# Mamba stage of a vision tower: the causal convolution moved from VectorE to TensorE, with u and z in one bank

**Profiler page.** One profiled execution on the slowest core, in us unless ns is written; L12 is line 12 of the kernel. 1 busy time (PEld: TensorE's weight loads), 2 busy tenths in 40 slices (PEclk: granted clock), 3 DMA queues, 4 the chain that ended last, 5 costly groups with the idle time before them and its releaser, 6 DMA issues. The chain is left out here.

```text
span 1028.4 us, 17129 instructions; the slowest of 8 cores (1015.5 to 1028.4 us)
## 1 busy us (share of the span) xinstructions
PE 789.0 (77%) x5386; PEld 690.4 (67%) x5386; DVE 741.2 (72%) x1709; ACT 550.7 (54%) x1690; POOL 402.9 (39%) x409
## 2 busy tenths in 40 slices
PE   3755778678588898788888878888887888878856
PEld 2655667567477787677777767777776777767734
DVE  1363314231289988999999989998999999999951
ACT  2132231323366766666666756666766676665631
POOL 1000000010045654555555555565555565555540
PEclk9857857565668967988888888988898998888985
DMA  7303234100000110101011010101201011000010
GB/s 172 84 1 108 64 82 112 55 1 1 1 1 1 56 57 1 56 1 56 2 56 40 17 56 2 56 1 56 57 1 56 1 57 52 5 1 1 2 31 8
DMA packets 17267, 37.69 MB, mean 37 GB/s; under 512 B 4407, under 2 KB 11088, under 8 KB 16952
## 3 DMA queue, kind: packets, MB, share of 16 engines
q1 hardware_dynamic: 17176, 36.59, 13.0%
HBM read 36.47 MB, written 0.11 MB: 36 GB/s over the span
## 5 line engine op out<-in xcount | busy, mean ns | idle before, releaser
L1815 POOL TENSOR_TENSOR m_hid<-m_hid,m_rows 128x432 f32<-128x432 f32 x256 | 281.5, 1100 | 331.9 <-DVE m_hid L1828 324.3
L1852 PE MATMUL ps<-m_hid,ident 128*128 128x216 f32 x1024 | 295.6, 433 | 45.4 <-POOL m_hid L1815 42.4
L1828 DVE TENSOR_TENSOR_SCAN m_hid<-m_decay,ps 128x432 f32<-128x432 f32 x256 | 268.4, 1048 | 16.3 <-ACT m_decay L1776 4.2
L1852 PEld LDWEIGHTS ps<-m_hid,ident 128*128 128x128 f32 x1024 | 220.6, 235 | 71.5 <-POOL m_hid L1815 62.8
L1751 ACT ACTIVATE m_decay<-m_dt,m_a_neg 128x70 f32<-128x70 f32 x768 | 196.8, 339 | 68.0 <-DVE m_dt L1688 68.0
L1795 DVE TENSOR_TENSOR ps<-m_dtu,ps 128x432 f32<-128x432 f32 x256 | 155.2, 606 | 7.0 <-issue 0.4
L1764 POOL TENSOR_TENSOR m_exponent<-m_dt,m_a_neg 128x432 f32<-128x432 f32 x128 | 115.1, 919 | 0.0
L1701 PEld LDWEIGHTS ps<-m_parts,m_pick 96*128 96x128 bf16 x1024 | 61.2, 108 | 50.9 <-issue 44.3
L1701 PE MATMUL ps<-m_parts,m_pick 96*128 96x72 bf16 x1024 | 69.4, 208 | 33.8 <-ACT m_rows L1735 29.1
L1776 ACT ACTIVATE m_decay<-m_exponent 128x420 f32<-128x420 f32 x128 | 69.0, 541 | 0.3 <-POOL m_exponent L1764 0.3
L269 POOL MEMSET at_v<- 72x408 f32 x3 | 1.3, 435 | 149.1 <-POOLq L128 149.1
(11 more groups left out here) (278 smaller groups left out, 1195.2 us busy)
## 6 DMA issues: line engine op xcount, KB each, us to landing
m_w_in<-in_m_w_in SPq DMA_DIRECT2D x16, 576.0 KB
m_w_scan<-in_m_w_scan SPq DMA_DIRECT2D x16, 313.5 KB
m_w_mid<-in_m_w_mid SPq DMA_DIRECT2D x16, 223.5 KB
m_diag_d<-in_m_diag_d SPq DMA_DIRECT2D x16, 192.0 KB
moe_w<-in_moe_w SPq DMA_DIRECT2D x2, 1344.0 KB, 10.6
f_w<-in_f_w SPq DMA_DIRECT2D x4, 576.0 KB, 6.5
m_w_dt<-in_m_w_dt SPq DMA_DIRECT2D x16, 73.5 KB
f_w<-in_f_w SPq DMA_DIRECT2D x2, 384.0 KB
```

The source lines that it names most:

```text
L1815: pool.tensor_tensor(mine, mine, spread(rows[:, s % 2, r, :]), ALU.mult).then_inc(sem["pool_read"], 1)
L1828: dve.tensor_tensor_scan(unit_of(hid, s, unit).rearrange("p n j t -> p (n j t)"), unit_of(decay, s, unit).rearrange("p n j t -> p (n j t)" ...
L1852: last = pe.matmul(ps[:, Y_BANK, :JW], ident[:, :], hid[:, s % 2, n, :, :].rearrange("p j t -> p (j t)"), start=False, stop=unit == SUM_OR ...
```

**Old kernel.**

- time, median of 3: 1029.02 us (1026.67 to 1034.53)
- the profiled execution: 1030.13 us, span of its slowest core 1028.4 us
- span of all cores: 1015.5 to 1028.4 us
- busy share of the span: PE 77%, PEld 67%, DVE 72%, ACT 54%, POOL 39%
- mean granted TensorE clock, core 0: 0.798 of full speed
- instructions: 17129

**Task.**

```python
def causal_conv(u, w, b):            # depthwise, K = 4 taps
    uc = jnp.swapaxes(u, 1, 2)
    y = lax.conv_general_dilated(uc, w, (1,), [(K - 1, 0)], dimension_numbers=('NCH', 'OIH', 'NCH'), feature_group_count=I)
    return jnp.swapaxes(y + b[None, :, None], 1, 2)

def mamba_layer(x, p):
    in_w, cw, cb, xp_w, dtw, dtb, a_log, dp, ow, nw = p
    h = rmsnorm(x, nw)
    xz = jnp.einsum('blh,ch->blc', h, in_w)
    u, z = jnp.split(xz, 2, axis=-1)
    u = jax.nn.silu(causal_conv(u, cw, cb))
    proj = jnp.einsum('bli,ci->blc', u, xp_w)
    dt_r, Bm, Cm = (proj[..., :R], proj[..., R:R + N], proj[..., R + N:])
    dt = jax.nn.softplus(jnp.einsum('blr,ir->bli', dt_r, dtw) + dtb)
    A = -jnp.exp(a_log)
    y = selective_scan(u, dt, A, Bm, Cm, dp)   # h = exp(dt A) h + (dt u) B;  y = sum_n h C + D u
    y = y * jax.nn.silu(z)
    return x + jnp.einsum('bli,hi->blh', y, ow)
```

**Modification.** Norm: x is multiplied by the norm's weight and factor on VectorE before both projections, in two instructions, and the scaling of the input weights on ScalarE goes away. u: it is projected from that x into the bank of dt, and ScalarE copies it to SBUF. Convolution: TensorE adds a bias product of 216 columns and twelve products with diagonal 128 x 128 weights, and these diagonals are a new load of 768 KB per layer. u and z then stand side by side in one bank, and the clip, the three sigmoid steps and the product with the sigmoid are one instruction of 432 columns each instead of two of 216; VectorE's list has the clip and the product one right after the other. The drive has two banks instead of one, the rows of B and C share two banks instead of three, the weights have two slots instead of three, and part of the series of dt lies in PSUM. All four lists of calls are new. The diff, cut to its core:

```diff
-SLOTS = 3
+SLOTS = 2
...
             for name in ("m_w_in", "m_w_mid", "m_w_scan", "m_diag_d"):
                 sp.dma_start(held[name][:, layer % SLOTS, :, :], a[name][layer]).then_inc(got, 16)
             sp.dma_start(held["m_w_dt"][:, layer % SLOTS, :], a["m_w_dt"][layer]).then_inc(got, 16)
+            sp.dma_start(held["m_diag_c"][:, layer % SLOTS, :, :, :], a["m_diag_c"][layer]).then_inc(got, 16)
...
-            U_BANK, DT_BANK, D_RING, Y_BANK, A_BANK, DRIVE_BANK, OUT_BANK = 0, 1, (2, 3), 4, 5, 6, 7
-            Z_BANK = DT_BANK
+            TAP_ORDER = tuple((j, back) for j in range(JC) for back in range(4))
+            FILLS = 2 * -(-UNITS // ROWS_PER_BANK)
+            UZ_BANK, DT_BANK, ROW_RING, Y_BANK, DRIVE_RING, OUT_BANK = 0, 1, (2, 3), 4, (5, 6), 7
...
+                def scale_x(dve, s):
+                    if not there(s):
+                        return
+                    if s == 0:
+                        dve.wait_ge(sem["norm_got"], 16)
+                    if s >= 2:
+                        dve.wait_ge(sem["convolved"], s - 1)
+                    dve.wait_ge(sem["rstd_made"], s + 1)
+                    for k in range(KC):
+                        last = dve.scalar_tensor_tensor(hn[:, s % 2, k, :], x[:, k, cols(s)], w_norm[:, s // GROUPS, k:k + 1], mean_of(), ALU.mult, ALU.mult)
+                    last.then_inc(sem["normed"], 1)
+                def in_proj(pe, s, place, first_col):
+                    for k in range(KC):
+                        last = pe.matmul(place, w_in[:, slot(s), k, first_col:first_col + 128], hn[:, s % 2, k, :], start=k == 0, stop=k == KC - 1)
+                    return last
+                def u_proj(pe, s):
+                    if not there(s):
+                        return
+                    pe.wait_ge(sem["normed"], s + 1)
+                    weights_there(pe, s)
                     if s:
...
-                def fold_norm(act, layer):
-                    if layer >= LAYERS:
-                        return
-                    if layer == 0:
-                        act.wait_ge(sem["norm_got"], 16)
-                    weights_there(act, layer * GROUPS)
-                    for k in range(KC):
-                        last = act.activation(w_in[:, layer % SLOTS, k, :], w_in[:, layer % SLOTS, k, :], ACT.Copy,
-                                              scale=w_norm[:, layer, k:k + 1])
-                    last.then_inc(sem["folded"], 1)
...
+                        in_proj(pe, s, chunk(UZ_BANK, JC + j), DI + j * 128)
+                def copy_u(act, s):
+                    if not there(s):
+                        return
+                    act.wait_ge(sem["u_made"], s + 1)
                     if s:
+                        act.wait_ge(sem["convolved"], s)
+                    act.activation(us[:, :, :], three(DT_BANK), ACT.Copy).then_inc(sem["u_copied"], 1)
+                def conv_u(pe, s):
+                    if not there(s):
+                        return
+                    pe.wait_ge(sem["u_copied"], s + 1)
+                    if s == 0:
+                        pe.wait_ge(sem["bias_got"], 32)
+                    pe.matmul(ps[:, UZ_BANK, :JW], conv_b[:, s // GROUPS, :], chunk_of[:, :], start=True, stop=False, skip_group_check=True)
+                    for j, back in TAP_ORDER:
+                        last = pe.matmul(images(conv(j))[:, :, back:], diag_c[:, slot(s), j, 3 - back, :], images(us[:, j, :])[:, :, :N - back],
+                                         start=False, stop=(j, back) == TAP_ORDER[-1], skip_group_check=True)
+                    last.then_inc(sem["convolved"], 1)
+                def clip(dve, s):
+                    if not there(s):
+                        return
+                    dve.wait_ge(sem["convolved"], s + 1)
                     if s:
                         dve.wait_ge(sem["u_ready"], s)
...
+                    dve.tensor_scalar(sig[:, :], ps[:, UZ_BANK, :2 * JW], -LOG_RANGE, None, ALU.max).then_inc(sem["clipped"], 1)
+                def sigmoid(act, s):
+                    if not there(s):
+                        return
+                    act.wait_ge(sem["clipped"], s + 1)
+                    act.activation(sig[:, :], sig[:, :], ACT.Exp, scale=-1.0).then_inc(sem["sig_steps"], 1)
+                    act.wait_ge(sem["sig_steps"], 2 * s + 1)
+                    act.activation(sig[:, :], sig[:, :], ACT.Ln, bias=1.0).then_inc(sem["sig_steps"], 1)
+                    act.wait_ge(sem["sig_steps"], 2 * s + 2)
+                    act.activation(sig[:, :], sig[:, :], ACT.Exp, scale=-1.0).then_inc(sem["sig_made"], 1)
+                def silu(dve, s):
+                    if not there(s):
+                        return
+                    dve.wait_ge(sem["sig_made"], s + 1)
                     if s >= 2:
                         dve.wait_ge(sem["y_summed"], UNITS * (s - 2) + 1)
...
                     pe.wait_ge(sem["split4"], s + 1)
+                    if kind:
+                        if s or f > 1:
+                            before, fills_ago = (s, which - 1) if which else (s - 1, FILLS // 2 - 1)
+                            pe.wait_ge(sem["driven"], UNITS * before + min(UNITS, (fills_ago + 1) * ROWS_PER_BANK))
+                    elif s or f:
+                        pe.wait_ge(sem["rows_copied"], (s * FILLS + f) // 2)
+                    places = [state + ST * kind for group in units_of(which) for state in range(ST)[states(group)]]
+                    for at, place in enumerate(places):
+                        last = pe.matmul(ps[:, row_bank(s, f), at * W:(at + 1) * W], pick[:, place, :], parts[:, s % 2, :], start=True, stop=True)
+                    last.then_inc(sem["filled"], 1)
...
+                def driven(unit):
+                    return ps[:, DRIVE_RING[unit % 2], :STATES_PER_UNIT * JW]
+                def row_of_dve(s, unit):
+                    at = unit % ROWS_PER_BANK * UW
+                    return spread(ps[:, row_bank(s, 2 * (unit // ROWS_PER_BANK)), at:at + UW])
+                def drive(dve, s, unit):
+                    if not there(s):
+                        return
+                    if s or unit >= 2:
+                        dve.wait_ge(sem["scanned"], UNITS * s + unit - 1)
+                    dve.wait_ge(sem["filled"], FILLS * s + 2 * (unit // ROWS_PER_BANK) + 1)
                     dve.wait_ge(sem["dtu_made"], s + 1)
-                    dve.tensor_tensor(driven(), every_state(dtu[:, s % 2, :, :]), row_of_dve(s, r),
-                                      ALU.mult).then_inc(sem["row_used"], 1)
...
-                            exponents(pool, s - 3, 6)
-                            exponents(pool, s - 3, 7)
-                            read_pool(pool, s - 3, 2)
-                            read_pool(pool, s - 3, 3)
-                            read_pool(pool, s - 3, 4)
-                            read_pool(pool, s - 3, 5)
-                            read_pool(pool, s - 3, 6)
-                            read_pool(pool, s - 3, 7)
-                            read_pool(pool, s - 2, 0)
-                            exponents(pool, s - 2, 4)
+                        for s in range(4, STEPS + 5):
+                            read_pool(pool, s - 5, 6)
+                            read_pool(pool, s - 5, 7)
+                            exponents(pool, s - 4, 4)
+                            exponents(pool, s - 4, 5)
+                            read_pool(pool, s - 4, 0)
+                            read_pool(pool, s - 4, 1)
+                            read_pool(pool, s - 4, 2)
+                            read_pool(pool, s - 4, 3)
+                            exponents(pool, s - 4, 6)
+                            exponents(pool, s - 4, 7)
+                            read_pool(pool, s - 4, 4)
+                            read_pool(pool, s - 4, 5)
                     @block.tensor
                     def _(pe):
                         for s in range(-1, STEPS + 1):
-                            bc_proj(pe, s)
-                            dt_proj(pe, s)
-                            sum_y(pe, s - 1, 3)
-                            fill_d(pe, s - 1, 2)
-                            sum_y(pe, s - 1, 4)
-                            fill_a(pe, s, 0)
-                            sum_y(pe, s - 1, 5)
-                            fill_d(pe, s, 0)
-                            fill_d(pe, s, 1)
+                            fill(pe, s, 1)
                             sum_y(pe, s - 1, 6)
+                            fill(pe, s, 2)
                             sum_y(pe, s - 1, 7)
-                            z_proj(pe, s)
+                            skip_y(pe, s)
                             out_proj(pe, s - 1)
-                            skip_y(pe, s)
+                            fill(pe, s, 3)
+                            sum_y(pe, s, 0)
                             mean(pe, s + 1)
-                            fill_a(pe, s, 1)
```

(121 more changed lines are left out.)

216 lines of the change are left out of this document (59 added, 157 removed).

**Outcome.** The edit cost 6.0% of the run time.

The kernel with the change takes 1094.19 us (median of 4 runs, 1092.39 to 1095.57) against 1031.78 us beside it: 1.060 times as long, with a 95% interval of 1.054 to 1.067. The profiled execution took 1093.59 us, with a span of 1091.8 us on its slowest core.

What follows compares the result with a forecast made beforehand. The prediction took the chain of calls through the engines, about 23 us a step, as the bound, with TensorE near 22. Taken as 22.8 against 22.2, 32 x 0.6 = 19 us more gave 1048 us, range 990 to 1090.

Steps and rivals of the forecast that it cites:

- VectorE's work: Mamba stage: with taps and scaling of u gone and joint instructions, VectorE would need about 16 us a step.
- The taps: Convolution taps leaving VectorE: 9 x 0.286 + 3 x 0.349 = 3.6 us a step saved.
- What TensorE gains: Convolution on TensorE: twelve products at 3.1 to 3.3 us a step, plus about 0.4 for the bias.
- TensorE's capacity: Mamba step: 18.3 us of TensorE work plus the convolution gives about 22 us, so the old pace is nearly its bound.
- The chain: Mamba step, sum into x through norm, convolution, sigmoid, scans and gate to the next sum: about 23 us, taken as 22.8.
- The difference: Mamba step after against before: 22.8 against 22.2 us, thus 0.6 us more in each of 32 steps.
- The clock: TensorE's bound of about 22 us a step would be less if the busier engine is granted a higher clock.
- The larger load of weights: Weights per layer: 768 KB more and one slot fewer, with about a step of time, should be hidden.
- The two drive banks: Would close gaps between drive and scan; with full clock and overlap, 20.7 us a step and 981 us.
- VectorE's idle time between clip and product: Clip, three sigmoid steps and product take 3.0 us of the chain, with VectorE idle between clip and product.

**Why the time went the way that was forecast, and three times as far.**

The prediction was 1048 us with a range of 990 to 1090; the kernel took 1094.19 us. It had the direction, and the loop through all engines as what sets the new pace; the size was wrong. The median moved by 62 us where 19 were forecast. The main cause: each step became one loop of waits through all engines that lasts 22.43 us at full clock, where the shortest steps of before last 21.13 us, and TensorE's stretches at half clock now lengthen it to 23.89 us on average.

**What sets the new time.** VectorE is no longer the limit. Before the change it was busy 110 of 120 us, and the shortest steps lasted 21.13 us. Now it is busy 86 of 120, and the step is one closed chain through all of the engines: gate, output projection, sum into x, norm, projections, convolution, clip, sigmoid, product, low-rank and dt projections, and back to the gate. This chain lasts 22.43 us when TensorE has its full clock all along: with unread products put where TensorE waits, nine steps on one core had it, and eight of them lasted 22.43 or 22.44 us. But the kernel with the change does not have it. In every step behind the first TensorE waits 1.40 us for VectorE's product of u and z and 0.56 to 0.93 us for the gate, and its clock falls to half in a pattern of two steps. In one of them it is at half for 3.4 us behind the wait for the gate: the output projection takes 2.13 us instead of 1.18, and the step lasts 23.68 us. In the other it has been at half for 6.8 us from shortly after the wait of 1.40 us in the step ahead: the sums of states before the gate are slowed, the output projection starts 4.44 us into the step instead of 2.77, and the step lasts 24.11 us. These are 1.25 and 1.68 us above 22.43. The mean step came to 23.89 us.

In the kernel before there is half clock too. In one step it lay from 636.4 us to 643 us, across the projection of dt and sums of states. The timeline of before, by stretches (PE, PEld, DVE, ACT, POOL, clock, DMA share, GB/s):

```profile
636.40:638.00 1.60, 1.54 (x8) 1.44 (x7) 1.50 (x6) 0.00 (x0) 0.89 (x1) 0.50 0.00 0
638.00:639.80 1.80, 1.80 (x9) 1.52 (x9) 1.38 (x2) 1.39 (x4) 0.85 (x1) 0.50 0.03 9
639.80:641.70 1.90, 1.90 (x13) 1.62 (x11) 1.81 (x3) 0.00 (x0) 0.25 (x1) 0.50 0.00 0
622.12:644.73 22.61, 18.33 (x128) 16.17 (x128) 20.76 (x45) 14.01 (x47) 12.22 (x13) 0.85 0.01 2
644.73:665.87 21.14, 17.37 (x128) 15.19 (x128) 19.99 (x44) 15.21 (x47) 12.23 (x13) 0.92 0.24 68
```

VectorE is busy 4.7 of the first 5.3 us, and still that step lasted 22.61 us, at a mean clock of 0.85; the next lasted 21.14 us at 0.92, as short as a step at full clock. So half clock beside a busy VectorE was not always free.

**The sum of the 63 us between the two profiled spans.** From the shortest steps, 22.43 - 21.13 = 1.30 us in each of thirty steps are the longer chain: 39 us. What the mean lies above the shortest is 1.46 us after and 1.03 before: 0.43 us x 30 = 13 us from the clock. The first step took 30.32 us instead of 23.17, for its projections and its convolution ran wholly at half clock (5.23 and 5.39 us instead of 2.90 and 2.89): 7 us, on four cores of eight, the slowest among them. The stage's first product of dt and u came 4 us later, at 288.9 instead of 284.9 us, again with the convolution at half clock. That makes 63. The division between chain and clock is arithmetic on step lengths. That 22.43 and 21.13 us are the lengths at full clock was seen, for steps of just these lengths at a clock of 1.00 stand in the kernels of after and of before that were given unread products. That each of the two acts was tried by a change. With unread products in the two gaps the granted clock rose from 0.89 to 0.96 and the kernel took 1061.81 us, 32 us less with more work to do. With nine of the convolution's twelve products left out, and the granted clock still at 0.89, it took 1038.11 us, 56 us less. At a like clock (0.96 and 0.94), the kernel after with these unread products has mean steps of 22.83 us on its slowest core, and the kernel before with three unread products of 216 columns in each step (1027.13 us) 21.48 us on one of its faster cores, so that the clock alone does not make the difference.

The Trainium skill, in "TensorE: Matmul & The Clock Gate", section "HAM oscillation — how this bites in real kernels", says that waits between bursts of products put TensorE back to half its clock and that work shaped to keep it fed avoids this. The trace agrees in kind: 0.89 to 0.96 as the gaps were filled. Here waits of no more than 1.40 us went with it.

**Point by point.**

- VectorE's work, forecast to fall from 20.2 to about 16 us a step: too low. It was 17.1 us (85.73 of 120 us, times 23.89). The taps were put at 3.6 us as twelve single durations, but they overlap: three and nine of them stand in the trace of before at 0.87 and 1.85 us, thus 2.7. As VectorE is not the limit, this cost the forecast nothing.
- What TensorE gains, forecast at 3.5 to 3.7 us for the convolution: right, 3.45 us at full clock.
- That TensorE's capacity is nearly the new bound: wrong as a limit. Adding about 1.0 us of work to each step made the kernel faster by 24 us.
- The chain, forecast at 23 us and taken as 22.8: right within 0.4 us as a length at full clock, and the step that failed begins here. Its terms for TensorE were read at full clock (1.5 us for six projections), and the total was then taken for the mean step, with nothing for half clock, and set against a mean step of before, 22.2 us, which holds that kernel's own stretches at half clock. Like with like is 22.43 against 21.13. The difference was put at 0.6 us and measures 1.30, or 1.73 with the clock.
- The clock, which was expected to help if anything ("less if the busier engine is granted a higher clock"): this is the other half of the failed step. The granted clock did rise, 0.87 to 0.89, and it cost more than before, 1.46 us a step against 1.03, because of where in the step it fell.
- The start of the stage was not in the sum: 11 us, 7 of them in the first step.
- In the prediction's own terms: 19 us forecast, 11 less for the chain at 22.43 instead of 22.8, 44 more for the 1.46 us of half clock in thirty steps that the sum had at nothing, and 11 more for the start, make 63.
- The larger load of weights is hidden, as forecast: 302 GB/s from 637.8 to 640.8 us of a step, and neither VectorE nor TensorE is shown waiting for a transfer between 500 and 900 us.
- The two drive banks do what was said: two drives run in 1.13 us back to back. It saves work of an engine that then waits.
- VectorE's idle time between clip and product was forecast and is there, 1.82 us in every step. But with a scan put into it the kernel took 1091.25 us, no gain that stands out: the next wait, for two projections on TensorE, grew from 0.36 to 1.33 us.

What stays open: how the stretches at half clock pick their place, and how one that lay beside a busy VectorE lengthened a step of before. With one sum of states moved behind the convolution it went into the convolution, 5.24 us instead of 2.89, and the kernel took 1101.80 us. And the convolution was not put back on VectorE in the new order of calls, so that the share of the new order in the longer chain is not known apart from that of the convolution's place, nor that of the sigmoid made for u and z together.

**What to carry to other kernels.**

When work moves off the busiest engine onto one that takes part in every hand-over, look first for the loop that closes through all engines, and add it up at one clock, for both kernels: compare the shortest steps with each other, not a full-clock sum with a mean. Then ask where in the step TensorE waits, and what comes right after the waits, since the clock may fall there. Half clock cost both kernels something, 1.03 us a step where VectorE set the pace and 1.46 where the loop through TensorE did, and in the second unread products bought back 32 us. A wait filled in an engine's fixed list gains nothing if the call that fills it was hiding the next wait.

**What the runs showed of the hardware.**

Adding work to TensorE made a kernel faster, twice: seven products that nobody reads, 1.8 us a step, took 32 us off.

A mean granted clock of 0.89 hid a loss of 44 us in thirty steps: where TensorE's stretches at half clock lay in the loop, a step lasted 23.68 or 24.11 us, and with the full clock throughout 22.43.

VectorE's product of dt and u, 128x216 with both inputs in SBUF, had a median of 754 ns before and has 382 ns after, on the same data. The kernel before has both lengths: the first such product of the stage, at 284.9 us with GpSimd idle, took 382 ns, and the other 31 started inside a GpSimd instruction, with some 0.51 us of it left, and took 749 to 757 ns. In one step it started at 622.12 us, inside a GpSimd instruction that ran from 621.54 us for 1.09 us; in the kernel after GpSimd's next instruction waits for that same dt, and starts at 629.72 us, behind the product's start at 629.66. The Trainium skill, in "SBUF — State Buffer", section "SBUF: two separate sides", says that VectorE with two inputs in SBUF and GpSimd, where it reads SBUF too, share one pair of ports, that whichever starts first keeps it, and that the other is blocked for as long. The two orders of starts and the 372 ns between them agree with it in kind; the product became 0.37 us longer and not the whole 0.51 us that GpSimd had left, and in the kernel after an earlier GpSimd instruction, recorded from 628.66 us for 1.10 us, ends 0.1 us behind the product's start without a mark on it. No run tried it alone.
